# Row maxima of the second attention layer put into the score operand by TensorE and ScalarE instead of by small transfers

## What was changed

In layer 1 the eight small transfers per head go. Instead TensorE multiplies each column of maxima (as weights, the one column repeated for two output rows) with the identity, four matmuls of 128 columns into a new PSUM bank `ps_m` of two rows, after the first product chunk of the step and before the first score chunk. ScalarE copies the two rows of 512 from `ps_m` into the slot, after the rounding of half the probabilities at the start of its step, and TensorE waits for that copy before the transposed scores of layer 1. The wait of VectorE for the transfers, ahead of overwriting the maxima, goes as well. Layer 0 keeps its transfers.

```diff
@@ -43,7 +43,7 @@
 SLOTS = 4
 TURNS = HEADS // SLOTS
 SLOT_LOADS = 16
-SHIFTS = (SHIFT_ROWS * 16, SHIFT_ROWS * SC * 16)
+SHIFTS = SHIFT_ROWS * 16
 ROW_PARTS = {"q": (0, 0, 1), "k": (0, 1, 0)}
 ROW_TARGETS = {"q": ((0, 1), (2,)), "k": ((0, 2), (1,))}
 STORES = {"k0": (CBN + 1) * 2 * 16, "q0": CBN * 2 * 16, "k1": KEYS1 * 2 * 16, "q1": CBN * 2 * 16}
@@ -182,6 +182,7 @@
         ps_t = ctx.enter_context(nc.psum_tensor("ps_t", [P, 2, 512], F32))
         ps_w = [ctx.enter_context(nc.psum_tensor(f"ps_w{i}", [P, 512], F32)) for i in range(2)]
         ps_b = ctx.enter_context(nc.psum_tensor("ps_b", [P, 512], F32))
+        ps_m = ctx.enter_context(nc.psum_tensor("ps_m", [P, 512], F32))
         ring = [ps_s[:, 0, :], ps_s[:, 1, :], ps_t[:, 0, :], ps_t[:, 1, :]]
 
         late_ring = [ps_w[0][:, :], ps_w[1][:, :], ps_b[:, :]]
@@ -227,7 +228,9 @@
         pt_block = [sem(f"pt_block{l}") for l in range(2)]
         low_block = [sem(f"low_block{l}") for l in range(2)]
         low_last = sem("low_last")
-        rows_in = [[sem(f"rows_in{l}{i}") for i in range(SLOTS)] for l in range(2)]
+        maxT_done = sem("maxT_done")
+        shift_in = sem("shift_in")
+        rows_in = [sem(f"rows_in{i}") for i in range(SLOTS)]
         gram_high = sem("gram_high")
         v0_high, v_high = sem("v0_high"), sem("v_high")
         v0_in = sem("v0_in")
@@ -281,9 +284,9 @@
             step(batch, -2, SLOTS - 2, -1, False, False, True, True, b)
             step(batch, -1, SLOTS - 1, -1, False, True, True, True, b)
 
-        def rows_loaded(eng, b, l, k, turn):
-
-            eng.wait_ge(rows_in[l][k % SLOTS], SHIFTS[l] * (TURNS * b + turn + k // SLOTS + 1))
+        def rows_loaded(eng, b, k, turn):
+
+            eng.wait_ge(rows_in[k % SLOTS], SHIFTS * (TURNS * b + turn + k // SLOTS + 1))
 
         def run_heads0(step, eng, b):
 
@@ -387,33 +390,29 @@
                     store(name, m)
                     if ROWS[name, m] > CB[m]:
                         store(name, m, "k1", CB[m])
-                shift(batch, l, 0, 0)
-                shift(batch, l, 1, 1)
+                if l == 0:
+                    shift(batch, 0, 0)
+                    shift(batch, 1, 1)
                 for name in names:
                     sp.wait_ge(stored[name], STORES[name] * (batch + 1))
                 sp.sem_inc(passed, 1)
                 for turn in range(TURNS - 1):
                     for k in range(SLOTS):
                         load_slots(batch, l, turn + 1, k)
-                        shift(batch, l, SLOTS * turn + k + 2, (k + 2) % SLOTS)
-                for k in range(2, SLOTS):
-                    shift(batch, l, HEADS - SLOTS + k, k)
+                        if l == 0:
+                            shift(batch, SLOTS * turn + k + 2, (k + 2) % SLOTS)
+                if l == 0:
+                    for k in range(2, SLOTS):
+                        shift(batch, HEADS - SLOTS + k, k)
                 if l == 0 and b is not FIRST:
                     store_outputs(b)
 
-            def shift(b, l, n, k):
-
-                if l == 0:
-                    sp.wait_ge(max_half, 2 * (HEADS * b + n + 1) + CREDIT)
-                    for r in range(SHIFT_ROWS):
-                        sp.dma_start(q_slots[SHIFT_ROW + r:SHIFT_ROW + r + 1, k, :].bitcast(F32),
-                                     row_max[0][k % 2][:, r, :].bitcast(F32)).then_inc(rows_in[0][k], 16)
-                else:
-                    for c in range(SC):
-                        sp.wait_ge(max_chunk, SC * (HEADS * b + n) + c + 1 + CREDIT)
-                        for r in range(SHIFT_ROWS):
-                            sp.dma_start(q_slots[SHIFT_ROW + r:SHIFT_ROW + r + 1, k, P * c:P * c + P].bitcast(F32),
-                                         row_max[1][k % 2][:, c, :].bitcast(F32)).then_inc(rows_in[1][k], 16)
+            def shift(b, n, k):
+
+                sp.wait_ge(max_half, 2 * (HEADS * b + n + 1) + CREDIT)
+                for r in range(SHIFT_ROWS):
+                    sp.dma_start(q_slots[SHIFT_ROW + r:SHIFT_ROW + r + 1, k, :].bitcast(F32),
+                                 row_max[0][k % 2][:, r, :].bitcast(F32)).then_inc(rows_in[k], 16)
 
             def store_outputs(b):
                 for m in range(CBN):
@@ -561,6 +560,12 @@
                 rows = ROWS[name, m]
                 nc.scalar.activation(parts[name][0][0:rows, m, :], bank(name, m)[0:rows, :], ACT.Copy).then_inc(high_in, 1)
 
+            def shift(b, n, k):
+
+                act.wait_ge(maxT_done, HEADS * b + n + 2)
+                nc.scalar.activation(q_slot[(k + 1) % SLOTS][SHIFT_ROW:ALL_ROWS, :], ps_m[0:SHIFT_ROWS, :], ACT.Copy)\
+                    .then_inc(shift_in, 1)
+
             def expT(b, l, n, par, t):
 
                 g = HEADS * b + n
@@ -612,6 +617,7 @@
                 first, second = not use and not transposed, not use and transposed
                 if transposed:
                     half_rounded(1 - par, g + 1)
+                    shift(b, n, k)
                 if second:
                     gram_rows(b, 2)
                     act.wait_ge(stored["k1"], STORES["k1"] * (b + 1))
@@ -803,7 +809,7 @@
                 if transposed:
                     lowT(b, 0, n, par, 0)
                 if scores_next and not first:
-                    rows_loaded(dve, b, 0, k + 1, turn)
+                    rows_loaded(dve, b, k + 1, turn)
                     maxima0(b, n + 3, 0, 1 - par)
                 if outputs:
                     output(last, 1)
@@ -828,9 +834,7 @@
 
                     if c == 0:
 
-                        if use:
-                            dve.wait_ge(sz_moved, g + 1)
-                            rows_loaded(dve, b, 1, k, turn)
+                        dve.wait_ge(sz_moved, g + 1) if use else None
                     dve.wait_ge(s_chunk, SC * (g + 2) + c + 1)
                     nc.vector.tensor_copy(sz[par][:, c, 0:IPN], ps_s[:, c % 2, TEXT1:T])
                     nc.vector.tensor_reduce(out=row_max[1][par][:, c, 0:1], in_=ps_s[:, c % 2, 0:TEXT1], axis=AX.X,
@@ -1060,12 +1064,21 @@
 
             def scoresT_of(l, g, k, t):
 
+                if t == 0 and l == 1:
+                    pe.wait_ge(shift_in, g + 2)
                 pe.wait_ge(pt_block[l], TB * (g + 1) + t - 1 + CREDIT1)
                 scoresT_block((k + 1) % SLOTS, t, ps_t[:, t % 2, :]).then_inc(st_block[l], 1)
 
             def wait_slot(b, l, k, turn, ahead):
 
                 pe.wait_ge(slots_in[l][(k + ahead) % SLOTS], HEAD_LOADS * b + SLOT_LOADS * (turn + (k + ahead) // SLOTS) + CREDIT)
+
+            def head_maxT(par):
+
+                for c in range(SC):
+                    last = mm(ps_m[0:SHIFT_ROWS, P * c:P * c + P], row_max[1][par][:, c, :].to_broadcast([P, SHIFT_ROWS]),
+                              ident_r[:, :], True, True)
+                last.then_inc(maxT_done, 1)
 
             def step0(b, n, k, turn, use, transposed, scores, scores_next, last=FIRST):
                 par = k % 2
@@ -1113,7 +1126,7 @@
                     values_high(1)
                     values_high(2)
                 if transposed:
-                    rows_loaded(pe, b, 0, k + 1, turn)
+                    rows_loaded(pe, b, k + 1, turn)
                     scoresT_of(0, g, k, 0)
                 if use:
                     values_high(3)
@@ -1196,6 +1209,9 @@
                     pe.wait_ge(pt_block[1], TB * (g + 1) + CREDIT1)
                     pe.wait_ge(v_in, g + 1)
                     gram_product(0)
+                if transposed:
+                    pe.wait_ge(max_chunk, SC * (g + 2) + CREDIT)
+                    head_maxT(1 - par)
                 if scores:
                     scores_of(0)
                 if second:
@@ -1204,7 +1220,6 @@
                 if use:
                     gram_product(1)
                 if transposed:
-                    rows_loaded(pe, b, 1, k + 1, turn)
                     scoresT_of(1, g, k, 0)
                 if scores:
                     scores_of(1)
```

## The computation

```python
q = heads(hidden_states @ W_q)
k_t = heads(text_ehs @ W_k)
v_t = heads(text_ehs @ W_v)
scores_t = jnp.einsum('bhsd,bhtd->bhst', q, k_t) * attn_scale
probs_t = jax.nn.softmax(scores_t, axis=-1)
text_out = jnp.einsum('bhst,bhtd->bhsd', probs_t, v_t)
...
attn_scores = jnp.einsum('bhsd,bhnd->bhsn', q, k_ip) * attn_scale
qsem = jnp.einsum('bhst,bte->bhse', probs_t, text_ehs)
qsem = _l2norm(qsem)
ip_n = _l2norm(ip_ehs)
sem = jnp.einsum('bhse,bne->bhsn', qsem, ip_n)
fused = attn_scores + SEM_SCALE * sem
probs_ip = jax.nn.softmax(fused, axis=-1)
probs_ip = probs_ip * spatial_mask[None, None, :, None]
ip_out = jnp.einsum('bhsn,bhnd->bhsd', probs_ip, v_ip)
...
out = (text_out + IP_SCALE * ip_out) @ W_out + b_out + residual
```

## The kernel as it stood

| | |
|---|---|
| time, median of 3 | 1656.38 us (1655.8 to 1657.75) |
| the profiled execution | 1655.8 us, span 1654.0 us |
| granted TensorE clock, mean | 0.987 of full speed |
| TensorE matmul busy | 1554.6 us, 94% of the span |
| VectorE busy | 1274.6 us, 77% |
| ScalarE busy | 1044.3 us, 63% |
| GpSimd busy | 531.1 us, 32% |
| chain that ended last | TensorE 44%, VectorE 32%, ScalarE 14%, issue 5% |

### Its profile

The page is one execution under the profiler, slowest core; times in us unless marked ns, Lnnn a source line. Parts: engine busy times, 40 slices in busy tenths (PEclk is TensorE's granted clock), DMA queues, the critical chain, the costliest instruction groups (busy, mean ns, idle before and its releaser), DMA issues.

```text
span 1654.0 us, 25777 instructions
## 1 busy us (share of the span) xinstructions
PE 1554.6 (94%) x7616; PEld 1169.5 (71%) x7616; DVE 1274.6 (77%) x3548; ACT 1044.3 (63%) x2239; POOL 531.1 (32%) x1313
## 2 busy tenths in 40 slices
PE   6899999999999999999999989999999999999993
PEld 3565489999556449999856637999965654899991
DVE  3598379988789638899779935999877983798985
ACT  1588267776278537777438835777725882677760
POOL 0244034443034214444204402444402440344430
PEclk9899999999999999999999999999999999999996
DMA  9110321111411222111131123111140113111110
GB/s 309 50 40 21 105 57 21 22 24 17 125 30 42 71 64 61 21 20 16 55 92 39 35 88 85 21 21 21 13 139 20 40 37 105 16 21 26 21 18 16
DMA packets 159699, 84.52 MB, mean 51 GB/s; under 512 B 121396, under 2 KB 130372, under 8 KB 159560
## 3 DMA queue, kind: packets, MB, share of 16 engines
q1 hardware_dynamic: 156888, 77.75, 18.8%
q10 hardware_dynamic: 2672, 5.13, 0.9%
HBM read 41.75 MB, written 34.10 MB: 46 GB/s over the span
## 4 chain that ended last, share of the span: by engine, by line
PE 44%; DVE 32%; ACT 14%; issue 5%; SPq 2%; DMA 1%; POOL 1%; POOLq 0%; ACTq 0%; DVEq 0%
PE ps_w L1021 19%; PE ps_s L1021 12%; DVE probsT_low L770 10%; PE ps_t L1021 8%; DVE row_max L836 8%; DVE stat L845 5%; DVE probs L860 5%; ACT probs L602 4%; ACT probsT L576 4%; ACT probsT_high L568 3%; PE ps_b L1021 3%; ACT probs L587 3%; PE ps_b L1146 2%; DVE head_out L859 1%; POOL exp_bias L501 1%
## 5 line engine op out<-in xcount | busy, mean ns | idle before, releaser
L568 ACT ACTIVATE probsT_high<-ps_t 128x512 fp32r<-128x512 f32 x640 | 383.6, 599 | 88.4 <-PE ps_t L1021 84.1
L770 DVE TENSOR_TENSOR probsT_low<-probsT,probsT_high 128x512 fp32r<-128x512 f32 x560 | 385.0, 688 | 53.5 <-ACT probsT L576 53.3
L576 ACT ACTIVATE probsT<-ps_t 128x512 f32<-128x512 f32 x640 | 387.4, 605 | 0.0
L1021 PE MATMUL ps_w<-gram,probsT_high 128*128 128x416 f32 (+2 forms) x1280 | 382.4, 310 | 0.0
L1021 PE MATMUL ps_w<-gram_low,probsT_high 128*128 128x384 f32 (+2 forms) x1280 | 352.2, 304 | 0.0
L602 ACT ACTIVATE probs<-ps_s,exp_bias 128x508 f32<-128x508 f32 x320 | 223.0, 697 | 185.9 <-POOL exp_bias L501 135.0
L1021 PE MATMUL ps_s<-slots 96*128 96x512 f32 x640 | 281.8, 482 | 27.1 <-DVE row_max L785 9.8
L501 POOL TENSOR_SCALAR exp_bias<-row_max 128x1 f32<-128x1 f32 x320 | 107.5, 336 | 550.7 <-DVE row_max L836 550.7
L1021 PE MATMUL ps_t<-slots 98*128 98x512 f32 x640 | 252.6, 416 | 1.7 <-ACT probsT L576 1.4
L1021 PEld LDWEIGHTS ps_w<-gram_low,probsT_high 128*128 128x128 f32 (+1 forms) x1280 | 241.9, 189 | 7.0
L1021 PE MATMUL ps_w<-gram,probsT_low 128*128 128x400 f32 (+2 forms) x1280 | 246.4, 314 | 0.0
(11 more groups left out here) (167 smaller groups left out, 1978.9 us busy)
## 6 DMA issues: line engine op xcount, KB each, us to landing
slots<-parts SPq DMA_DIRECT2D x128, 192.0 KB, 3.3
slots<-row_max SPq DMA_DIRECT2D x640, 0.5 KB, 2.0
parts<-probsT_high SPq DMA_DIRECT2D x16, 512.0 KB, 4.2
parts<-probsT_high SPq DMA_DIRECT2D x24, 256.0 KB, 3.9
parts<-probsT_low SPq DMA_DIRECT2D x8, 512.0 KB, 3.6
parts<-x_sb SPq DMA_DIRECT2D x8, 512.0 KB, 3.9
slots<-probsT_high SPq DMA_DIRECT2D x24, 128.0 KB, 3.3
parts<-probsT_low SPq DMA_DIRECT2D x12, 256.0 KB, 3.6
```

Of the source, the lines that this page charges most:

```text
L568: nc.scalar.activation(probsT_high[1 - par][:, t, :], ps_t[:, t % 2, :], ACT.Exp, scale=SCALE)
L576: nc.scalar.activation(probsT[:, t, :], ps_t[:, t % 2, :], ACT.Exp, scale=SCALE).then_inc(pt_block[l], 1)
L770: nc.vector.tensor_tensor(probsT_low[1 - par][:, t, :], probsT[:, t, :], probsT_high[1 - par][:, t, :].bitcast(F32), ALU.subtract).then_in ...
L1021: return nc.tensor.matmul(out, lhsT, rhs, start=start, stop=stop)
```

## Timing with the edit

Change in run time: +0.51%.

The changed kernel takes 1663.59 us (1662.46 to 1670.63, 8 runs), the kernel before in the same runs 1656.52 us (1655.69 to 1657.86); the ratio is 1.0051, with a 95% interval of 1.0036 to 1.0067. Of the variants further down, one execution in ten took far longer than the rest (3488.33 us with two matmuls per head, 2699.53 us with none); these two are left out of the ratios, though not of the medians.

A forecast was written before the change was run, and what follows sets the result against it. Three engines were taken as balanced within a few tenths of a microsecond, TensorE with almost no slack. 0.35 less 0.23 left about 0.1 us per head, 8 us over 80 heads; 5 us taken: 1661 us, 8 in 10 between 1652 and 1669.

The forecast's parts named there:

- The transfers are off the path and worth nothing: Layer 1: removing 640 small transfers of maxima gains about nothing, as they land in 2.0 us and no large TensorE wait names them.
- The copy on ScalarE is free: The 2x512 copy costs about 0.5 us but falls where ScalarE idles 1.56 us before the exponential.
- Four matmuls cost 0.35 us per head: Four 128-column matmuls before the first score chunk, priced at 0.09 us each, add about 0.35 us per head on TensorE.
- The idle time before the fourth score chunk swallows 0.23 us: TensorE's gap before the fourth score chunk, about 0.23 us, takes up that much of the matmuls' delay.
- VectorE's product step may come 0.29 us later before its low part is late: In a layer 1 head, VectorE's product step can slip 0.29 us without delaying its low part, partly swallowing TensorE's delay.
- What is left is 0.12 us per head, of which a bit over half counts, since VectorE's chain may still set the period: 0.35 less 0.23, about 0.1 us per head: 8 us over 80 heads if TensorE sets the period; 5 us taken.
- The way to the other side: Matmuls under 0.06 us fit the slack, each batch's layer 1 start gains 1 us: 1652 us; over 0.2% faster given 0.15.

## Review

### Why the prediction was right, and where its terms were off

The change replaced 640 small transfers of row maxima in layer 1 by four matmuls on TensorE and a copy on ScalarE per head. The kernel went from 1656.52 to 1663.59 us, ratio 1.0051 (1.0036 to 1.0067); 1661 us, slower, was predicted.

The main cause is the time of the four matmuls on TensorE. They take 0.24 us per head, about 0.165 us of TensorE's wait for ScalarE could be used for them, and the period of a head went from 9.88 to 9.96 us. The four stages of layer 1 became 7.2 us longer together, out of a total of 7.1 us. Adding the matmuls alone to the kernel before, with the transfers kept, gave the same period of 9.96 us. Taking the matmuls away from the changed kernel, with copy and waits kept, gave 9.88 us and 1656.46 us. Making them twice gave 10.20 us and 1684.33 us.

| matmuls per head | added on TensorE | period of a head | layer 1, four stages | transposed block to fourth chunk | second to fourth chunk |
|---|---|---|---|---|---|
| none, kernel before | 0 | 9.88 us | 746.0 us | 0.425 us | 3.16 us |
| none, with copy, without transfers | 0 | 9.88 us | 746.6 us | 0.41 us | 3.16 us |
| 2 | 0.12 us | 9.90 us | 748.5 us | 0.29 us | 3.05 us |
| 4, the change | 0.24 us | 9.96 us | 753.2 us | 0.26 us | 3.00 us |
| 4, on the kernel before | 0.24 us | 9.96 us | 753.7 us | 0.26 us | 3.00 us |
| 8 | 0.48 us | 10.20 us | 771.4 us | 0.26 us | 3.00 us |

A head has four score chunks and four transposed blocks of TensorE. The fourth score chunk waits in every one of these kernels for ScalarE's exponential of the second: its weight load starts 0.05 us after it. That wait gave way by 0.165 us and then no further, since ScalarE in its turn waits for a transposed block that the matmuls delay. So it is a loop through TensorE and ScalarE that has no slack left, and TensorE is not free of waits: its weight load is still idle for 0.30 us before the fourth chunk.

Point by point:

- *The transfers are off the path and worth nothing.* Right, as far as measured: without them and without the matmuls, though with the copy, the kernel took 1656.46 us against 1656.72 us, ratio 0.9996 (0.9984 to 1.0007). The reading was that a head's maxima are ready 4.2 us before their use and the transfers land in 2.0 us.
- *The copy on ScalarE is free.* Right by the same run, which has the copy; that run measures copy and transfers together. The copy takes 0.59 us and leaves 1.31 us of idle time behind it in the head that was read, 0.95 us in the median.
- *Four matmuls cost 0.35 us per head.* Too large; they took 0.24 us, 0.06 us each. The figure was read from products of 128 columns whose weights are 128 columns wide (0.09 us from one to the next); those of the change are two columns wide. The Trainium skill says that sustained pairs of weight load and 128-column matmul come about 81 ns apart, and that the gap of an isolated matmul is N/2.4 + 2.5 ns, about 56 ns for 128 columns ("TensorE: Matmul & The Clock Gate", section "Back-to-back issue gap"). The trace is near the second, at 60 ns, where the weights are narrow, and nearer the first, at 90 ns (97 ns in the median of 72 heads), where they are wide.
- *The idle time before the fourth score chunk swallows 0.23 us.* Right place, too large: 0.165 us as the median of 72 heads. The one head that was read took 9.92 us, the median is 9.88 us; it had 0.46 us between the two starts, where the median is 0.425 us, and the least of that distance was taken as 0.23 us, where it stays at 0.26 us with four and with eight matmuls.
- *VectorE's product step may come 0.29 us later before its low part is late.* Near: in the change that step came 0.24 us later in the head, the low part 0.06 us. What the sum left out lies between them, GpSimd's bias of the second chunk: it now falls behind the start of the low part and takes 0.63 us instead of 0.21 us. The exponential then starts 0.09 us after its end, where before it started 0.65 us after it.
- *What is left is 0.12 us per head, of which a bit over half counts, since VectorE's chain may still set the period.* Left were 0.08 us, and all of it counted: 9.88 less 0.165 plus 0.24 gives 9.96 us. The two errors, a remainder too large and a discount on it, in part cancelled, to 5 us where 7 us were measured. That the time came so near is luck to that extent.
- *The way to the other side, matmuls under 0.06 us that fit the slack, and 1 us gained at the start of layer 1 in each batch element.* The cost came just to that edge, yet four times 0.06 is 0.24 us and the slack was 0.165 us. With two matmuls, 0.12 us, nearly all of it did fit (period 9.90 us). The gain did not come: without transfers and matmuls the ways from one layer 1 to the next were 212.56, 212.58 and 212.96 us, against 212.63, 212.52 and 212.93 us before.

How much more work fits on TensorE can't be read from its busy share. In the window of 300 to 350 us it was busy for 49.70 of 50 us before and for 49.84 after. The Trainium skill says so of matmul busy time ("Perfetto Trace Analysis", section "Identifying the Most-Contended Engine"), since pipelined matmuls hide it, and recommends MFU (the matmul work done against the engine's peak) and the busy share of the weight loads; the latter went from 46.03 to 46.73 of 50 us, which moves more but names no slack either. What did show it was the distance between the starts of two neighbouring matmuls, set against the same pair's distance with more work put ahead of it: 0.425 against 0.26 us.

Two matmuls, 0.12 us, cost 0.02 us per head although 0.165 us could be used. There too the bias of the second chunk fell behind the low part, took 0.67 us, and the exponential started 0.05 us later in the head, the fourth chunk 0.02 us later. Why GpSimd's operation lasts until just after VectorE's is not shown by these runs.

### What to carry to other kernels

Where several engines are balanced within tenths of a microsecond per step, moving work from an idle path (here small transfers that nobody waited for) to an engine in the loop that sets the period costs its duration less the slack of that loop. Read the slack as the median distance between the starts of the two instructions around the wait, over many steps, against the least that it reaches when more work is put ahead; busy shares and the shares of the chain don't show it. The least need not be free of waits, so look which engine the second instruction still follows. And a shift of a tenth of a microsecond can change the duration of an operation elsewhere, as that of GpSimd here. Price a matmul by one with weights of the same width, not only the same number of moving columns.

### What the runs showed of the hardware that was not expected

- Four matmuls of 128 moving columns with weights of two columns start 0.06 us apart; one with weights of 128 columns was followed by the next after 0.09 us (0.097 us in the median of 72 heads). The weight loads themselves show 84 ns and 189 ns. Both overlap with matmuls.
- GpSimd's operation on one column of maxima (the bias of the second chunk) takes 0.21 us when it starts 0.05 us ahead of VectorE's low part, and 0.63 to 0.67 us when it starts 0.09 to 0.13 us behind it; it then ends 0.07 us after the low part. This holds in the medians of all six kernels, and over all such operations the mean went from 336 to 429 ns with the change, which makes up the 29 us by which GpSimd's busy time grew.
- Between batch elements TensorE is partly idle for a few microseconds, with pauses of 0.23 and 1.47 us. In the profiled execution of the changed kernel the granted clock then stood at 0.50 (1.2 GHz) for 3.4 us after two of three such places, at a cost of about 2 us each time, and stayed at 1.00 after the first. It occurred in the kernel with half the matmuls too, and executions of the kernel before with a mean clock of 0.984 at 1659.8 us point the same way, while the profiled execution with twice the matmuls had none; one of its four executions, at 0.981, took 1688.78 us. So what TensorE did in layer 1 doesn't decide it by these traces; what does is open. It makes runs of one kernel differ by up to 9 us, more than the change itself, so that the period of a head was the better measure here than the median of four runs.
